# Score and maxima products of an attention unit as pairs of 64-row products, with a third bank for the maxima, value sums in SBUF and values in two groups

### Which function is being tuned?

```python
x = x + xattn(layernorm(x), ctx)                     # x: (2, 1024, 256)
y = layernorm(x)
q, k, v = y @ Wq, y @ Wk, y @ Wv                     # 8 heads of 64
attn = softmax((q * 64 ** -0.5) @ k.T)               # 1024 x 1024 for each batch and head
proj = (attn @ v) @ Wo + bo                          # for each head
gate = sigmoid(y @ Ws), kept where it is among the top 3 of 8, else 0
x = x + sum over heads of proj * gate
```

### What was edited?

q and k of one half of the tokens are projected with the halves' stacks swapped: `[q; k]` for half 0 and `[k; q]` for half 1. Each is split by one operation over all 128 rows, and small DMAs copy k to the other 64 rows. A maximum's product and each of the three terms of the scores are now 64-row products, issued in pairs on the upper and the lower rows; the negated maximum is a fourth pair, of a matrix of ones and zeros with `max_rows`. The maxima use three banks from unit 2 on. The value sums stand in one PSUM bank and are copied to SBUF by ScalarE, where they are scaled and split. The value products run in two groups of four tiles, and there are seven buffers of exponentials instead of five.

The diff, cut to its core; where old lines are left out, they stand in the listing above.

```diff
-    NPB = 5
-    FIRST_MAX = 4
+    NPB = 7
...
+        def rows(g):
+            return slice(g * DH, (g + 1) * DH)
+        def keys_of(parts, other, s, g, half):
+            return other[s][rows(g), :] if half == g else parts[s][rows(g), half, :]
+        def max_bank(v, m):
+            if v < 2:
+                return unit_half(psM, m % 2)
+            return (psM[:, 0:HALF], psM[:, HALF:2 * HALF], psO[:, HALF:2 * HALF])[m % 3]
+        def qk_bank(z, half):
+            return unit_half(psM, half) if z == 0 else unit_half(psO, half) if z == 1 else unit_half((psM, psO)[half], 1)
...
+            def copy_k_hi(z, half):
+                sp.wait_ge(hi_kept, NH * z + half + 1)
+                sp.dma_start(k_hi[z % NS][rows(half), :].bitcast(F32),
+                             qk_hi[z % NS][rows(1 - half), half, :].bitcast(F32)).then_inc(k_hi_set[half], 16)
+            def copy_k_lo(z, half):
+                sp.wait_ge(lo_kept, NH * z + half + 1)
+                sp.dma_start(k_lo[z % NS][rows(half), :].bitcast(F32),
+                             qk_lo[z % NS][rows(1 - half), half, :].bitcast(F32)).then_inc(k_lo_set[half], 16)
...
             def set_max(v):
                 sp.wait_ge(max_kept, v + 1)
-                sp.dma_start(qm[v % NS][DH:DH + 2, :].bitcast(F32).rearrange("a (t p) -> a t p", p=P),
-                             neg_max[:, :].bitcast(F32)).then_inc(max_set, 16)
+                for g in range(NH):
+                    sp.dma_start(max_rows[v % 2][g * DH:g * DH + 2, :].bitcast(F32).rearrange("a (t p) -> a t p", p=P),
+                                 neg_max[g * NT:(g + 1) * NT, :].bitcast(F32)).then_inc(max_set, 16)
...
+                    for half in range(NH):
+                        copy_k_hi(u + 2, half)
                 if u + 1 < U:
                     set_max(u + 1)
                 if u + 2 < U:
-                    copy_q(u + 2)
+                    for half in range(NH):
+                        copy_k_lo(u + 2, half)
...
+            def keep_hi(z, half):
                 act.wait_ge(qk_done, NH * z + half + 1)
+                act.copy(qk_hi[z % NS][:, half, :], qk_bank(z, half)).then_inc(hi_kept, 1)
...
+            def keep_o_raw(w):
+                act.wait_ge(pv_done, NT * (w + 1))
+                if w >= 2:
+                    act.wait_ge(o_done, w - 1)
+                act.copy(o_raw[:, w % 2, :], unit_half(psO, 0)).then_inc(o_raw_kept, 1)
...
                         keep_o_hi(u - 1)
                     if t == 7 and u + 2 < U:
                         for half in range(NH):
                             keep_hi(u + 2, half)
+                    if t == 7 and u + 1 < U:
+                        keep_max(u + 1)
...
+            def keep_lo(z, half):
+                s = z % NS
+                dve.wait_ge(hi_kept, NH * z + half + 1)
+                dve.tensor_tensor(qk_lo[s][:, half, :], qk_bank(z, half), qk_hi[s][:, half, :], ALU.subtract).then_inc(lo_kept, 1)
...
             def find_max(v, m):
                 dve.wait_ge(max_scores, NH * NT * v + m + 1)
-                dve.reduce_max(row_max[:, m // NH, m % NH:m % NH + 1], unit_half(psM, m % NH), AX.X).then_inc(max_found, 1)
+                (half, tile), g = divmod(m // NH, NT // 2), m % NH
+                dve.reduce_max(row_max[:, g, tile, half:half + 1], max_bank(v, m), AX.X).then_inc(max_found, 1)
...
+            def scale_o(w):
+                dve.wait_ge(o_raw_kept, w + 1)
                 dve.wait_ge(wide_fetched, 32 * (w + 1))
-                sums = unit_half(psO, w % 2) if sums is None else sums
-                dve.tensor_tensor(sums, sums, wide[:, :], ALU.mult).then_inc(o_scaled, 1)
...
-            BIAS_AT = (2, 5, 7, 10, 12)
+            BIAS_AT = (4, 6, 8, 10, 12, 14)
             for u in range(U - 1):
                 for m in range(NH * NT):
                     find_max(u + 1, m)
                         add_bias(BIAS_AT.index(m))
                     if m == 3 and u > 1:
                         keep_o_lo(u - 2)
-                    if m == 8 and u:
+                    if m == 9 and u:
                         weigh(u - 1)
                 split_max(u + 1)
                 if u == 0:
-                    add_bias(5)
                     add_bias(6)
-                else:
-                    scale_o(u - 1)
+                    add_bias(7)
                 for half in range(NH):
                     if u + 2 < U:
                         keep_lo(u + 2, half)
-                if u == 0:
-                    add_bias(7)
+                if u:
+                    scale_o(u - 1)
             for t in range(NT):
                 if t:
                     add_last(t)
...
-            def project(z, half, dst=psM, terms=range(3)):
+            def project(z, half):
                 b = z % B
-                for n in terms:
-                    w, xT = ((wqk_hi, xT_hi), (wqk_hi, xT_lo), (wqk_lo, xT_hi))[n]
+                for n, (w, xT) in enumerate(((wqk_hi, xT_hi), (wqk_hi, xT_lo), (wqk_lo, xT_hi))):
                     for cc in range(CC):
-                        mm = pe.matmul(unit_half(dst, half), w[:, cc, :],
+                        mm = pe.matmul(qk_bank(z, half), w[:, cc, half * DH:half * DH + P],
                                        xT[:, cc, b * T + half * HALF:b * T + (half + 1) * HALF],
                                        start=(n == 0 and cc == 0), stop=(n == 2 and cc == CC - 1))
-                        if n == 2 and cc == CC - 1:
-                            mm.then_inc(qk_done, 1)
...
+                mm.then_inc(qk_done, 1)
+            def max_pair(v, p):
+                s, (half, t) = v % NS, divmod(p, NT // 2)
+                if p == 0:
+                    pe.wait_ge(hi_kept, NH * (v + 1))
+                if t == 0:
+                    pe.wait_ge(k_hi_set[half], 16 * (v + 1))
+                if p == 0:
+                    if v:
+                        pe.wait_ge(max_kept, v)
+                    if v != 1:
+                        pe.wait_ge(lo_kept, NH * (v + 1) if v == 0 else NH * v + 1)
+                elif v < 2:
+                    pe.wait_ge(max_found, NH * NT * v + 2 * p)
+                else:
+                    if p == 1:
+                        pe.wait_ge(lo_kept, NH * (v + 1))
+                    pe.wait_ge(max_found, NH * NT * v + 2 * p - 1)
+                for g in range(NH):
+                    pe.matmul(max_bank(v, 2 * p + g), qk_hi[s][rows(g), g, t * P:(t + 1) * P], keys_of(qk_hi, k_hi, s, g, half),
+                              start=True, stop=True).then_inc(max_scores, 1)
...
+            def score_tile(u, t):
+                n, s, (half, tile) = NT * u + t, u % NS, divmod(t, NT // 2)
+                view = slice(tile * P, (tile + 1) * P)
                 if n >= 2:
                     pe.wait_ge(exp_done, n - 1)
                 else:
                     pe.wait_ge(v_kept, G - 2 + 2 * n)
                 if t == 0:
+                    pe.wait_ge(lo_kept, NH * (u + 1))
+                if tile == 0:
+                    pe.wait_ge(k_lo_set[half], 16 * (u + 1))
+                for term in range(3):
+                    keys = (qk_lo, k_lo) if term == 2 else (qk_hi, k_hi)
+                    queries = qk_lo if term == 1 else qk_hi
+                    for g in range(NH):
+                        pe.matmul(unit_half(psS[:, n % 2, :], g), keys_of(*keys, s, g, half)[:, view], queries[s][rows(g), g, :],
+                                  start=(term == 0), stop=False)
+            def less_max(u, t):
+                n = NT * u + t
+                if t == 0:
+                    pe.wait_ge(ones_set, 5)
+                    pe.wait_ge(max_set, 32 * (u + 1))
+                for g in range(NH):
+                    mm = pe.matmul(unit_half(psS[:, n % 2, :], g), max_ones[rows(g), :], max_rows[u % 2][rows(g), :],
+                                   start=False, stop=True)
                 mm.then_inc(scores_done, 1)
...
             def pv_tile(u, t):
...
                 for half in range(NH):
-                    mm = pe.matmul(unit_half(psO, u % 2)[half * DH:(half + 1) * DH, :], v_raw[u % NS][:, t, :],
+                    mm = pe.matmul(unit_half(psO, 0)[rows(half), :], v_raw[u % NS][:, t, :],
                                    unit_half(prob[:, (NT * u + t) % NPB, :], half), start=(t == 0), stop=(t == NT - 1))
                 mm.then_inc(pv_done, 1)
...
                     pe.wait_ge(sum_done, (NT - 1) * (u + 1))
                 else:
                     pe.wait_ge(last_summed, NT - 1)
-                if u == 0:
-                    pe.wait_ge(base_done, G // 2)
-                else:
-                    pe.wait_ge(o_done, u)
+                if u < U - 1:
+                    pe.wait_ge(o_raw_kept, u + 1)
                 for part in range(ND):
-                    mm = pe.matmul(unit_half(psO, 1 - u % 2)[part * DW:(part + 1) * DW, 0:T // ND], ones[:, :],
```

(139 more changed lines are left out.)

105 lines of the change are left out of this document (28 added, 77 removed).

### What did one profiled run look like?

How to read it: one execution, slowest core, us unless ns; L and a number is a source line. 1 busy time by engine, 2 the same in 40 slices (tenths; PEclk the granted TensorE clock), 3 DMA queues, 4 the chain that set the end, 5 groups by cost and what they waited for, 6 DMA issues and landing times.

```text
span 483.6 us, 6537 instructions
## 1 busy us (share of the span) xinstructions
PE 463.4 (96%) x2361; PEld 283.9 (59%) x2361; DVE 347.7 (72%) x618; ACT 225.5 (47%) x324; POOL 293.5 (61%) x164
## 2 busy tenths in 40 slices
PE   7888989999999999999999999999999999999997
PEld 6776657654555555555555555555555555554597
DVE  4786776777787878787878777786868777785632
ACT  2347836443535354535354545353535353546400
POOL 3452324874959595858676876777677767673000
PEclk9998999999999999999999999999999999999999
DMA  8601225305121111101111111111111111620332
GB/s 286 215 1 23 87 88 163 115 9 211 28 51 39 30 44 35 45 22 46 37 42 33 35 55 25 45 23 56 23 45 23 44 24 45 135 85 3 109 101 100
DMA packets 24386, 31.77 MB, mean 66 GB/s; under 512 B 10401, under 2 KB 17058, under 8 KB 23970
## 3 DMA queue, kind: packets, MB, share of 16 engines
q1 hardware_dynamic: 21952, 26.43, 19.1%
q0 software_dynamic: 1152, 4.19, 2.9%
q10 hardware_dynamic: 1250, 0.72, 0.5%
HBM read 18.43 MB, written 8.52 MB: 56 GB/s over the span
## 4 chain that ended last, share of the span: by engine, by line
PE 68%; DVE 20%; ACT 7%; DMA 2%; issue 2%; SPq 1%; DVEq 0%; ACTq 0%
PE psO L1327 19%; PE psM L1179 12%; PE psS L1297 9%; PE psS L1309 9%; DVE row_max L881 5%; DVE k L821 4%; DVE kk L820 4%; DVE qq L816 4%; PE psS L1205 3%; ACT prob L703 3%; PE psS L1354 2%; DMA x_sb<-in_x_dram 2%; PE psM L1161 2%; PE psO L1343 2%; PE psM L1354 2%
## 5 line engine op out<-in xcount | busy, mean ns | idle before, releaser
L474 POOL TENSOR_TENSOR acc<-acc,prob 128x1024 f32<-128x1024 f32 x90 | 214.1, 2379 | 49.0 <-ACT prob L703 42.7
L881 DVE TENSOR_REDUCE row_max<-psM 128x1 f32<-128x512 f32 x256 | 169.5, 689 | 61.5 <-PE psM L1179 57.7
L703 ACT ACTIVATE prob<-psS 128x1024 f32<-128x1024 f32 x128 | 130.8, 1023 | 143.3 <-PE psS L1309 143.3
L1327 PE MATMUL psO<-prob,v_raw 128*64 128x512 f32 x512 | 123.8, 605 | 0.0
L1179 PE MATMUL psM<-kk,qq 128*128 128x512 f32 x256 | 100.5, 426 | 6.0 <-DVE row_max L881 3.1
L1297 PE MATMUL psS<-qq,kk 128*128 128x512 f32 x256 | 82.1, 402 | 0.0
L1309 PE MATMUL psS<-qm,k 66*128 66x512 f32 x256 | 80.4, 395 | 0.0
L1179 PEld LDWEIGHTS psM<-kk,qq 128*128 128x128 f32 x256 | 44.5, 187 | 57.0 <-issue 35.7
L1327 PEld LDWEIGHTS psO<-prob,v_raw 128*64 128x64 f32 x512 | 31.1, 136 | 56.3 <-issue 50.1
L474 POOL TENSOR_TENSOR acc<-prob 128x1024 f32<-128x1024 f32 x15 | 35.5, 2365 | 44.5 <-ACT prob L703 44.4
L1297 PEld LDWEIGHTS psS<-qq,kk 128*128 128x128 f32 x256 | 46.8, 188 | 23.4 <-issue 11.8
(11 more groups left out here) (181 smaller groups left out, 500.2 us busy)
## 6 DMA issues: line engine op xcount, KB each, us to landing
qm<-qq SPq DMA_DIRECT2D x16, 256.0 KB, 3.0
v_d<-xnT POOLq DMA_DIRECT2D x8, 512.0 KB, 3.8
v_raw<-v_d SPq DMA_DIRECT2D x16, 256.0 KB, 2.8
wide<-weight_d SPq DMA_DIRECT2D x32, 128.0 KB, 2.8
x_sb<-in_x_dram SPq DMA_DIRECT2D x4, 512.0 KB, 8.0
xnT<-in_x_t_dram SPq DMA_DIRECT2D x2, 1024.0 KB, 10.8
base_d<-x_sb SPq DMA_DIRECT2D x1, 2048.0 KB, 6.3
wo_raw<-in_L_ffn_Wo_dram SPq DMA_DIRECT2D x2, 512.0 KB, 6.2
```

Of the source, the lines that this page charges most:

```text
L474: nc.gpsimd.tensor_tensor(acc[:, u % 2, :], *ins, ALU.add).then_inc(sum_done, 1)
L703: act.activation(prob[:, s % NPB, :], psS[:, s % 2, :], ACT.Exp, scale=SCALE).then_inc(exp_done, 1)
L881: dve.reduce_max(row_max[:, m // NH, m % NH:m % NH + 1], unit_half(psM, m % NH), AX.X).then_inc(max_found, 1)
L1327: mm = pe.matmul(unit_half(psO, u % 2)[half * DH:(half + 1) * DH, :], v_raw[u % NS][:, t, :], unit_half(prob[:, (NT * u + t) % NPB, :], ha ...
```

### How fast was the old version?

| | |
|---|---|
| time, median of 3 runs | 485.1 us (484.59 to 485.65) |
| the profiled execution | 485.43 us, its span 483.6 us |
| granted TensorE clock, mean | 0.993 |
| TensorE busy | 463.4 us (96%) |
| VectorE busy | 347.7 us (72%) |
| GpSimd busy | 293.5 us (61%) |
| ScalarE busy | 225.5 us (47%) |
| chain of waits that ended last | TensorE 68%, VectorE 20%, ScalarE 7%, DMA 2% |
| VectorE's 256 reductions of the maxima (L881) | 689 ns each |
| GpSimd's additions of the denominators (L474) | 2379 ns each, 7 in a unit |
| the copy of q by DMA (`qm<-qq`), issue to landing | 3.0 us |

### Faster or slower?

The edit saved 3.3% of the run time.

| | before | after |
|---|---|---|
| time, median of 4 runs | 485.38 us (484.59 to 488.25) | 469.93 us (466.52 to 473.17) |
| the profiled execution, its span | 485.43 us, 483.6 us | 473.17 us, 471.3 us |
| granted TensorE clock, mean | 0.993 | 0.975 |
| TensorE busy | 463.4 us | 443.0 us |
| VectorE busy | 347.7 us | 321.1 us |

The ratio is 0.9671 (0.9591 to 0.975): 15 us faster. The after column's profile is of its slowest run; a second trace of the same kernel, of 466.75 us, stands with the experiments.

A forecast was written before the change was run, and what follows sets the result against it. TensorE was taken to bound the units: 20.6 us of work plus 1.2 of waits gives 21.8 for 23.6, 25 us over 14 units. Unit 0 costs 3 us more, the front saves 1 to 2: 461 us, 454 to 470.

The forecast's parts named there:

- shorter maxima products on TensorE: Maxima of each tile: two products become one 64-row pair, 0.47 to 0.235 us, saving 1.9 us of TensorE a unit.
- the third bank lets TensorE run ahead: Steady units: with VectorE's q and k split falling from six to two operations, it keeps waits from exceeding 1.2 us.
- The size of the steady gain: Steady units: 21.8 us for 23.6, 1.8 us saved in each of 14 units, 25 us.
- 20.6 us of work: TensorE's sum a unit: 9.4 maxima and scores, 7.5 values, 2.8 projections, about 0.9 denominators and transpose.
- 1.2 us of waits for VectorE: Tiles without value products between: VectorE's reductions need 1.4 us, TensorE 1.17; half the waits from remainder and weights.
- Unit 0: First unit: two banks, each pair waits for both reductions, about 2.05 us a tile; 3 us more than before.
- The front: Time ahead of unit 0: saves 1 to 2 us.
- The way to slower that I named: Turn of units: first tile waiting 2.2 us for DMA copies of k and maxima gives 490 us; slower 0.05.

### Why was the prediction right in direction, and which steps missed?

The forecast was 461 us, 454 to 470, and faster with a chance of 0.93; measured were 469.93 us against 485.38. The gain in the steady units was a little larger than forecast and the losses elsewhere much larger, so the time came out near the upper end of the range. That it lies inside is partly luck: the same kernel, run four times more, had a median of 472.64 us, outside it.

**The main cause: shorter maxima products on TensorE, cashed in through the third bank.** The forecast said that a pair of 64-row products costs as much as one full product and saves 1.9 us a unit. Pairs start 0.23 us apart, and steady units went from 23.62 to 21.49 us, 27.7 us over the thirteen steps between the copies. With every maxima pair issued twice, and nothing else touched, a unit took 23.67 us and the kernel 504.7 us. So the rest of the change is worth little in a steady unit by itself: 0.3 us at most, since in that run some 0.3 us of a unit is a wait for a slow small operation of VectorE. Nor is TensorE's time worth much by itself: the kernel before with its maxima products cut to half their columns kept 0.42 of the 1.9 us (23.20 us a unit, 479.4 us). With the pairs but only two banks a unit took 24.94 us and the kernel 518.4 us. The gain needs both; neither brings it alone. That the third bank is enough beside the pairs is not shown: the fewer splits on VectorE, the two groups of values and the further buffers stood in every run with pairs, and with the halved products the splits were among what TensorE waited for. The forecast had this condition in a subordinate clause ("the third bank lets TensorE run ahead"); it deserved to be a step.

The Trainium skill says this of such a change in "TensorEngine Tiling (Array Packing)", section "PSUM Bottleneck": tiling makes TensorE faster but not the emptying of PSUM, which may become the bottleneck (it says so of a fourfold speedup). The trace of the kernel with pairs and two banks agrees: TensorE stops for about 0.45 us behind a reduction at most pairs.

**The size of the steady gain.** I forecast 21.8 us for a unit out of 20.6 us of work and 1.2 us of waits for VectorE. It took 21.49. Four value tiles took 3.59 us, not 3.74, and that 0.3 us a unit is the difference. The waits came out in size, 1.25 us: a maxima pair takes 0.33 us, not 0.235, some 0.8 us over eight tiles, and five tiles take 0.09 us more still, 0.45 us. They are not idle time in the trace, which shows TensorE busy throughout. Part of them is waiting for VectorE: at 241.58 us the pair's weights are loaded only when a reduction has ended. But a pair behind value products costs 0.33 us too, with no such wait (240.31 to 240.64 us), so how much of the 1.25 us is VectorE's is not settled.

**Unit 0, the step that failed.** I put it at 3 us more than before; it took 34.5 us in both traces of the kernel, for 24.5 before, 10 us more. I had counted 2.05 us a tile for two banks and left out that the bias additions stand in the same chain: from the first addition on the pairs there come every 2.5 us, 1.87 to 1.97 without the bias. At the end the last additions stop TensorE for 3.3 us, and it then runs the projections at a granted clock of 0.50, 4.8 us for 2.9. With the bias left out and the two banks kept, unit 0 took 24.9 us and the kernel 460.0 us. Of the 9.6 us that went, about 3 are the distances of the pairs, 4.3 the end of the last tile and 1.9 the clock. The kernel before had the same bias additions in its unit 0 of 24.5 us, so the bias alone does not make the excess: it costs this much where each pair waits for both reductions and the addition since the last. A third bank in unit 0 was not tried.

**The turn to the last unit, not foreseen.** I took unit 14 to be like the others. It has no projections to hide the last reductions of the maxima, and VectorE's work on the denominators stands ahead of them. Against the kernel before, the step there is 0.6 us longer in a run of 466.75 us and 5.3 us longer in one of 473.17 us. Issuing the three large fetches later took away the wait for the denominators but neither a stop of 1.8 us, behind another small operation of VectorE, nor the time (471.4 us). Why the clock falls behind that stop in some runs is open.

**The front, the time ahead of unit 0.** I forecast 1 to 2 us saved. In five traces whose front is the changed one, unit 0 starts at 84.6, 84.7, 85.6, 87.5 and 89.2 us, against 84.3 in the trace before and 86.3 in that of the kernel before with halved products. In the slowest two the landing of an input load ends the wait, and products behind it run at about half the granted clock: sixteen take 3.6 to 3.7 us where they take 1.73 in the run of 466.75 us. No saving is seen, and whether the change costs anything there is not settled: the same front spreads by 4.6 us from run to run.

**The way to slower that I named,** that the first tile of a unit waits for the copies of k and of the maxima, did not come: TensorE waits for none of them in a steady unit. The copies of k's high part land in 2.2 us; they are issued from 246.5 us on, while the value products run, and the next unit starts at 250.9.

### What carries over to other kernels?

When a change makes one engine's share of a producer and consumer pair cheaper, price the buffer between them in the same sum: count the distance of two products as the producer's time plus what the consumer does until the buffer is free, and everything else that the consumer does in that stretch. Test the saving in the old structure too; if it buys little there, the buffer is the change. Recount the first and the last unit on their own, since what fills or hides a wait in the steady ones (a bank, a projection) may be missing there.

### What did the runs show of the hardware?

Small operations of VectorE on SBUF took very different times. `weight<-rden,gate` on 64 x 16 took 0.167 to 2.03 us in the kernel after. GpSimd was adding without a gap both where it was slow and, in the run of 466.75 us, where it was fast. The additions of the first run and then of the second:

```profile
407.78 9.89 POOL L511 TENSOR_TENSOR acc<-acc,prob 128x1024 f32<-128x1024 f32 x4
```

```profile
406.04 15.25 POOL L511 TENSOR_TENSOR acc<-acc,prob 128x1024 f32<-128x1024 f32 x6
```

What differs is where in an addition it came. If each group is cut into equal parts, an estimate, the slow operation came at 413.15 us, early in an addition that ended at 415.2, and ended with it (415.18); the fast one came at 411.06, as an addition ended (411.1). Scaling the value sums took 0.69 us every time while they stood in PSUM (L973, 0.691 to 0.700), and 0.68 to 2.88 us once both operands were in SBUF. The view of one source line, before and then after, has count, shortest, median and longest in ns, first and last start:

```profile
L973 DVE TENSOR_TENSOR psO<-psO,wide x15: 691/693/700, 128.1 to 453.8; 128x512 f32<-128x512 f32 x15
```

```profile
L1007 DVE TENSOR_TENSOR o_raw<-o_raw,wide x16: 681/690/2880, 141.1 to 455.6; 128x512 f32<-128x512 f32 x16
```

The Trainium skill, "SBUF — State Buffer", section "SBUF: two separate sides", gives the rule: VectorE with two SBUF inputs and GpSimd share a port pair as an exclusive lock for a whole instruction. The trace agrees: the slowest of these operations, 2.03 for 0.17 us and 2.88 for 0.68, exceed their short form by less than one GpSimd addition of 2.4 us. In the steady units of the changed kernel no cost shows: their thirteen steps lie within 0.05 us of one another. With the maxima's pairs issued twice the same kind of operation took 2.25 us and cost about 0.3 us in a steady unit, and at the end of unit 0 and at the turn to the last unit it stands ahead of what TensorE waits for.

The first of two like pairs behind a wait cost 0.33 us to the next, the second 0.24. The kernel with every maxima pair issued twice shows it:

```profile
257.74 0.49 PE L1216 MATMUL psM<-qk_hi 64*128 64x512 f32 x1
...
258.07 0.39 PE L1219 MATMUL psM<-qk_hi 64*128 64x512 f32 x1
...
258.31 0.39 PE L1343 MATMUL psS<-qk_hi 64*128 64x512 f32 x1
```

The weights of the first are loaded only when the wait has ended (in the changed kernel the load and the product both start at 241.58 us). It is not the wait alone. In the kernel before, a product whose wait was met about 0.3 us ahead took 0.24 us, and in the changed kernel a pair right behind value products takes 0.33 us without a wait for VectorE (240.31 to 240.64 us):

```profile
258.45 0.40 PE L1179 MATMUL psM<-kk,qq 128*128 128x512 f32 x1
258.69 0.62 PE L1297 MATMUL psS<-qq,kk 128*128 128x512 f32 x2
```
